# Packed rows instead of one gather per step in the third message pass of a four-layer graph network

## The edit

Pass three gathers the 782 packed columns too. Their tables are worked out in pass two, in the free end of `X`, with limits for both passes; the row indices replace the weights' table before pass three. SyncE relays pass three and brings `x` back part by part as its last slots are used. VectorE adds the scores of a group column by column, each at a slot from a register.

```diff
@@ SyncE
+            def part_back(c):
+                sp.dma_start(X[:, c * UN:c * UN + UN, :], x_dram[...]).then_inc(sem(f"x_back{c in X_LATE:d}"), 16)
+            def last_row(c):
+                low, high = c * UN * D // W, min(SLOTS - 1, -(-(c + 1) * UN * D // W) - 1)
+                return max(r for r in range(LT - SLOTS, LT) if low <= r % SLOTS <= high)
+            def rows_relayed(q):
+                behind, frees = (BATCH, LB) if q == 1 else (1, LB - RINGS)
+                for n in range(LB + behind):
+                    if n < LB:
+                        row_batch_in(sp, q, n)
+                        sp.sem_inc(sem("rows_landed"), 1)
+                    m = n - behind
+                    if not 0 <= m < frees:
+                        continue
+                    if m % GR == 0:
+                        ends = ends_at_batch(q, m, min(GR, frees - m))
+                    sp.wait_ge(sem("used"), ends[m % GR])
+                    if m < LB - RINGS:
+                        sp.sem_inc(sem("rows_free"), 1)
+                    if q == 1:
+                        for c in range(OUTER - 1):
+                            if last_row(c) // BATCH == m:
+                                part_back(c)
...
-            x_back(1)
+            part_back(OUTER - 1)
+            rows_relayed(1)
...
@@ GpSimd
-            for q in range(2):
+            pool.wait_ge(sem("table_stored"), 16 * OUTER * 2)
+            gathers(0)
+            for q in (1, 2):
                 pool.wait_ge(sem("table_stored"), 16 * OUTER * (q + 2))
-                gathers(q)
-            pool.wait_ge(sem("table_stored"), 16 * OUTER * 4)
-            gathers_of_rows()
+                gathers_of_rows(q)
...
@@ TensorE, scored_sums
+                        first = i * SLOTS + h * GR
+                        slot = slots_at(mybir.EngineType.PE, first, min(GR, S_REAL - first))
                         for k in range(GR):
-                            sum_step(1, i, h * GR + k)
+                            sum_of_row(1, i, h * GR + k, slot, None)
...
@@ VectorE, softmax_sums (pass two)
+                            if k == 5:
+                                row_tables(i * 2 + h)
+                                pack_rows(i * 2 + h)
...
@@ VectorE, leaky_exponents (pass three)
-                ring_in(1, i, h)
+                first = i * SLOTS + h * GR
+                n = min(GR, S_REAL - first)
+                slot = slots_at(mybir.EngineType.DVE, first, n)
+                dve.wait_ge(sem("rows_landed"), needs_at(mybir.EngineType.DVE, 1, (first + n) // BATCH - 1, 1)[0])
...
-                chain(tt(tg, tg, ring[:, h % 2 * GR:h % 2 * GR + GR, AUX2], ALU.add))
+                for k in range(n):
+                    ins = tt(tg[:, k:k + 1], tg[:, k:k + 1], blk(ring, slot[k], AUX2, AUX2 + 1), ALU.add)
+                chain(ins)
...
@@ VectorE, scored_sums (pass three)
-                            if k == 6:
-                                row_tables(i * 2 + h)
-                                pack_rows(i * 2 + h)
```

More of the change, by code:

```diff
@@ L132, in gnn_program @@
         slot_row = misc[0:1, 0:S].bitcast(I32)
-        need_row = misc[32:33, D + P:D + P + S_REAL // BATCH].bitcast(I32)
-        end_row = misc[32:33, S - 2 * P:S].bitcast(I32)
-        assert D + P + S_REAL // BATCH <= S - 2 * P
+        needs = S_REAL // BATCH
+        need_row = misc[32:33, D + P:D + P + 2 * needs].bitcast(I32)
+        end_row = misc[96:97, 0:4 * P].bitcast(I32)
+        assert D + P + 2 * needs <= S
         vT = onehot[:, :, :].rearrange("p k e -> p (k e)")[:, 0:UN * D].rearrange("p (k d) -> p k d", k=UN)
@@ L154, in gnn_program @@
         blocks_dram = nc.dram_tensor("blocks_dram", [1, S], I32, kind="Internal").ap()
-        ends_dram = nc.dram_tensor("ends_dram", [2, P], I32, kind="Internal").ap()
+        ends_dram = nc.dram_tensor("ends_dram", [4, P], I32, kind="Internal").ap()
         x_dram = nc.dram_tensor("x_dram", [NB * P, D], F32, kind="Internal").ap()
@@ L200, in gnn_program @@
         assert RSW % 2 == 0 and RSW // 2 + GR * P // 2 <= RING * W
[L201 to L204, removed]
+        pack_blk_i = row_src[:, 0:S_REAL]
+        pack_a, pack_b = (x_flat[:, NB * D - n * S_REAL:NB * D - (n - 1) * S_REAL] for n in (2, 1))
+        pack_a_i, pack_b_i = pack_a.bitcast(I32), pack_b.bitcast(I32)
+        assert 2 * S_REAL <= UN * D and SLOTS * W + 2 * P <= (NB - UN) * D
+        row_limit, row_ends, row_ends_i = coef[:, 0, 0:2], coef[:, 0, 2:4], coef[:, 0, 4:8].bitcast(I32)
         hots = onehot[:, 0:HOTS, :]
@@ L296, in blocks_at, with slots_at, needs_at, ends_at_batch @@
                 skip_runtime_bounds_check_because="set-up clamps the steps' blocks to NB - 1")[1]
-        def slots_at(first, n):
+        def slots_at(engine, first, n):
             return nc.values_load_multi_w_load_instructions(
-                slot_row[0:1, first:first + n], engines=(mybir.EngineType.PE,), min_val=0, max_val=SLOTS - 1,
+                slot_row[0:1, first:first + n], engines=(engine,), min_val=0, max_val=SLOTS - 1,
                 skip_runtime_bounds_check_because="a row's number less a multiple of SLOTS")[1]
-        def needs_at(first, n):
+        def needs_at(engine, q, first, n):
+            at = (q - 1) * needs + first
             return nc.values_load_multi_w_load_instructions(
-                need_row[0:1, first:first + n], engines=(mybir.EngineType.PE,), min_val=1, max_val=LB)[1]
-        def ends_at_batch(first, n):
+                need_row[0:1, at:at + n], engines=(engine,), min_val=(q - 1) * LB + 1, max_val=q * LB)[1]
+        def ends_at_batch(q, first, n):
+            at = (q - 1) * 2 * P + first
             return nc.values_load_multi_w_load_instructions(
-                end_row[0:1, first:first + n], engines=(mybir.EngineType.SP,), min_val=SLOTS + base(2) + 1,
-                max_val=SLOTS + base(2) + S_REAL)[1]
+                end_row[0:1, at:at + n], engines=(mybir.EngineType.SP,), min_val=SLOTS + base(q) + 1,
+                max_val=SLOTS + base(q) + S_REAL)[1]
         def base(q):
@@ L371, in batch_in, with rows_in_batch, row_batch_in @@
             eng.wait_ge(sem(f"batch_in{j}"), 16 * BATCH * (q * batch_turns(j) + i + ahead + 1))
-        def row_batch_in(eng, n):
-            j, rows = n % RINGS, BATCH if n < LB - 1 else LAST_ROWS
-            eng.wait_ge(sem(f"batch_in{j}"), 16 * (BATCH * (2 * batch_turns(j) + n // RINGS) + rows))
+        def rows_in_batch(n):
+            return BATCH if n < LB - 1 else LAST_ROWS
+        def row_batch_in(eng, q, n):
+            j = n % RINGS
+            before = BATCH * batch_turns(j) + (q - 1) * sum(rows_in_batch(m) for m in range(j, LB, RINGS))
+            eng.wait_ge(sem(f"batch_in{j}"), 16 * (before + BATCH * (n // RINGS) + rows_in_batch(n)))
         def blk(t, b, lo=0, hi=D):
@@ L448, in keep_x @@
                              X[:, c * UN:c * UN + UN, :]).then_inc(sem("x_kept"), 16)
+            def part_back(c):
+                sp.dma_start(X[:, c * UN:c * UN + UN, :], x_dram[c * UN * P:(c + 1) * UN * P, :].rearrange("(b p) d -> p b d", p=P)
+                             ).then_inc(sem(f"x_back{c in X_LATE:d}"), 16)
             def x_back(q):
@@ L455, in x_back @@
                         sp.wait_ge(sem("used"), base(q + 1) + min(slots if c + 2 < OUTER else SLOTS, S_REAL - S + SLOTS))
-                    sp.dma_start(X[:, c * UN:c * UN + UN, :], x_dram[c * UN * P:(c + 1) * UN * P, :].rearrange("(b p) d -> p b d", p=P)
-                                 ).then_inc(sem(f"x_back{c in X_LATE:d}"), 16)
+                    part_back(c)
[19 more added lines that the diff above has]
+                            if last_row(c) // BATCH == m:
+                                part_back(c)
             sp.wait_ge(sem("rows_out"), 16 * EC)
@@ L485, in _ @@
                 sp.dma_start(wide[name], row.to_broadcast([P, D])).then_inc(sem("vectors_in"), 16)
+            sp.wait_ge(sem("steps_out"), 16 * (EC + 2))
+            sp.wait_ge(sem("row_tables"), 1)
+            sp.dma_start(pack_blk_i, blocks_dram[:, 0:S_REAL].to_broadcast([P, S_REAL])).then_inc(sem("steps_out"), 16)
+            sp.wait_ge(sem("row_tables"), 2)
+            with nc.allow_non_contiguous_dma(reason="four columns"):
+                sp.dma_start(ends_dram.rearrange("j p -> p j"), row_ends_i).then_inc(sem("steps_out"), 16)
+            sp.wait_ge(sem("steps_out"), 16 * (EC + 4))
+            sp.dma_start(end_row, ends_dram.rearrange("(o j) p -> o (j p)", o=1)).then_inc(sem("steps_out"), 16)
+            sp.wait_ge(sem("row_tables"), 4)
             x_back(0)
@@ L494, in _ @@
                 store_part(c)
[L495 to L501, removed]
-            x_back(1)
+            sp.wait_ge(sem("steps_out"), 16 * (EC + 5))
+            sp.wait_ge(sem("x_kept"), 16 * OUTER * 2)
+            part_back(OUTER - 1)
+            rows_relayed(1)
             for c in range(OUTER):
@@ L510, in _ @@
                 store_part(c, A)
```

(49 more changed lines are left out.)

## What the kernel has to compute

```python
h = input @ W                                  # 6250 x 256
score_src, score_dst = h @ a1, h @ a2
edge_e = exp(-leaky_relu(score_src[src] + score_dst[dst], 0.2))
e_rowsum = segment_sum(edge_e, src, num_segments=N)
h_prime = segment_sum(edge_e[:, None] * h[dst], src, num_segments=N) / e_rowsum[:, None]
return elu(h_prime)                            # the fourth layer: segment_sum(feat[src], dst) / degree, two products
```

## Baseline

| | before |
|---|---|
| median of 3 runs (lowest to highest) | 4773.09 us (4772.56 to 4774.3) |
| profiled execution, time and span | 4773.54 us, span 4771.7 us |
| busy PE, DVE, ACT, POOL | 3099.2, 3192.1, 1784.6, 3116.8 us |
| gathers of passes two and three, L563 | 1660, 949 ns each |
| gathers of pass four, L575 | 782, 946 ns each |
| granted TensorE clock, mean | 0.811 of full |

### One profiled run, no edit

One profiled execution on the slowest core, in us unless ns is written; L12 is line 12 of the kernel. 1 busy time (PEld: TensorE's weight loads), 2 busy tenths in 40 slices (PEclk: granted clock), 3 DMA queues, 4 the chain that ended last, 5 costly groups with the idle time before them and its releaser, 6 DMA issues. The chain is left out here.

```text
span 4771.7 us, 57785 instructions
## 1 busy us (share of the span) xinstructions
PE 3099.2 (65%) x11120; PEld 2135.7 (45%) x11120; DVE 3192.1 (67%) x10167; ACT 1784.6 (37%) x4211; POOL 3116.8 (65%) x3289
## 2 busy tenths in 40 slices
PE   2888888886454665656655566655665766666675
PEld 1556566664333333334334443434443544444454
DVE  8999999998865666666677555655557544554455
ACT  5555555556762333333335433333336300000000
POOL 2777777773007777777741777777774377777776
PEclk7999999987776777777777888887887887877877
DMA  5444545442143334343434554554554544344444
GB/s 175 137 133 133 133 133 133 131 134 62 51 130 106 107 106 107 106 107 107 107 112 137 134 139 130 134 133 132 131 134 131 159 114 115 106 115 114 114 107 139
DMA packets 288789, 581.07 MB, mean 122 GB/s; under 512 B 62723, under 2 KB 170240, under 8 KB 288450
## 3 DMA queue, kind: packets, MB, share of 16 engines
q0 software_dynamic: 157152, 434.37, 34.5%
q1 hardware_dynamic: 98960, 107.71, 7.2%
q10 hardware_dynamic: 32338, 35.30, 2.7%
HBM read 525.04 MB, written 52.10 MB: 121 GB/s over the span
## 5 line engine op out<-in xcount | busy, mean ns | idle before, releaser
L563 POOL DMA_INDIRECT X<-table,src_tab x1660 | 1575.4, 949 | 886.1 <-issue 461.8
L701 PE MATMUL psum<-X,onehot 128*128 128x259 f32 x3320 | 1157.9, 490 | 487.5 <-ACT onehot L848 340.6
L1374 DVE SCALAR_TENSOR_TENSOR A<-A,psum 128x259 f32 x1660 | 701.8, 423 | 595.7 <-PE psum L692 402.0
L701 PEld LDWEIGHTS psum<-X,onehot 128*128 128x128 f32 x3320 | 712.6, 237 | 758.6 <-ACT onehot L848 525.9
L553 POOL DMA_INDIRECT X<-table,src_tab x832 | 794.7, 955 | 328.8 <-issue 237.3
L575 POOL DMA_INDIRECT X<-table,w_tab x782 | 740.1, 946 | 361.5 <-issue 237.0
L848 ACT ACTIVATE onehot<-G,zero_col,ecols 128x128 f32<-128x128 bf16 x1660 | 687.3, 481 | 645.8 <-PE psum L701 520.1
L1374 DVE SCALAR_TENSOR_TENSOR A<-A,same_tab,psum 128x259 f32 x1620 | 775.7, 479 | 113.1 <-PE psum L701 12.8
L692 PE MATMUL psum<-X,onehot 128*128 x1660 | 570.9, 498 | 324.6 <-SPq L516 133.5
L710 PE MATMUL psum<-H,G 128*128 x1664 | 566.7, 427 | 194.4 <-DVE G L1464 184.3
L692 PEld LDWEIGHTS psum<-X,onehot 128*128 128x128 f32 x1660 | 383.0, 246 | 486.2 <-issue 419.0
(11 more groups left out here) (420 smaller groups left out, 3215.6 us busy)
## 6 DMA issues: line engine op xcount, KB each, us to landing
X<-table,src_tab POOLq DMA_INDIRECT x2492, 2.8
plain<-rows_dram ACTq DMA_DIRECT2D x168, 160.0 KB, 3.3
plain<-rows_dram SPq DMA_DIRECT2D x104, 256.0 KB
table<-H SPq DMA_DIRECT2D x21, 906.5 KB, 6.0
x_dram<-X SPq DMA_DIRECT2D x21, 896.0 KB, 4.1
X<-x_dram SPq DMA_DIRECT2D x14, 896.0 KB, 5.2
X<-table,w_tab POOLq DMA_INDIRECT x782, 2.8
table<-A SPq DMA_DIRECT2D x7, 906.5 KB, 7.1
```

The lines of the kernel that those rows point to most:

```text
L563: pool.indirect_dma_start(ring[:, s % SLOTS, :], None, table, bass.IndirectOffsetOnAxis(src_tab[:, s:s + 1], 0)).then_inc(sem(f"batch_in{s ...
L701: pe.matmul(psum[:, k % ACC_BANKS, 0:W], hots[:, k % HOTS, :], ring[:, k, :], start=True, stop=True).then_inc(sem("used"), 1)
L1374: stt(total, total, same, psum[:, t % ACC_BANKS, 0:W], ALU.mult, ALU.add).then_inc(sem("sum_added"), 1)
```

## Expected

The prediction took GpSimd's issuing of gathers to bound pass three, before and narrowly after the change. From 4773 us, less 60 for gathers, plus 6 for late groups and 3 for x, it forecast 4722 us, range 4708 to 4765.

## On the chip

The kernel now needs 0.63% less time.

| | before | after |
|---|---|---|
| median (lowest to highest) | 4772.83 us (4771.99 to 4774.3) | 4742.7 us (4740.34 to 4745.8) |
| profiled execution: time, span | 4773.54, 4771.7 us | 4740.34, 4738.5 us |
| groups of 20 steps in pass three, mean | 25.15 us | 23.89 us |
| mean granted TensorE clock | 0.811 | 0.814 |

The changed kernel takes 30.1 us less; the ratio of the times is 0.9937, 95% interval 0.9925 to 0.9949. The two profiled executions, from which all that follows is read, lie 33.2 us apart.

A forecast was written before the change was run, and what follows sets the result against it.

The forecast's parts named there:

- The gathers' part of the forecast: Pass three, GpSimd: 48 of 830 gathers removed at 1.25 us each, 60 us saved while gathers stay the limit.
- VectorE's added work: Pass three, per group: 3.6 us more for 20 one-column additions, 1.3 us for slot registers; 4.9 x 41 = 201 us.
- 49 us to spare: Pass three: VectorE's 201 us of additions and register loads fit into 250 us, so gathers still set the pace, narrowly.
- the 250 us that VectorE was said to have to give: Pass three: 290 - 60 us of VectorE's waiting for rows, plus about 20 us of packing that leaves the pass.
- Six microseconds had been allowed for late groups: Pass three: 6 us added for groups where VectorE is late, as groups need 15 or 20 rows at a time.
- That pass two would take over the packing: Pass two: packing adds at most 2 to 3 us a group against a wait of 6.1 us, so nothing lost.
- The rival named beforehand: Pass three: register-addressed columns cost 0.3 us, VectorE adds 312 us against 250, kernel ends about 4784 us; slower given 0.09.
- The 3 us forecast for the last part of `x` coming back later: Behind pass three: one more part of x comes back only after the last sum, 3 us added.

## Looking back

### Why the prediction was right in direction and too large in size

In the third of the kernel's message passes, 830 gathers, one per step, were replaced by 782 packed ones. The gathers' part of the forecast was right. With 48 of 830 gathers of pass three gone, and each still 1.25 us, the gathers of the pass came to stand 60 us closer together. The kernel was forecast to take 4722 us and took 4742.7, a gain of 30.1 us where 51 were forecast. The time lies in the stated range, 4708 to 4765 us, but the range was not drawn for what happened: what the forecast said of VectorE did not hold.

**The main cause of the missing 21 us is that VectorE's loop over 20 steps, at 23.89 us, had become longer than the 23.6 us that the gathers of these steps take.** The forecast held that VectorE's added work would fit with 49 us to spare, so that the gathers would keep the pace. This is the step that failed. The added work was sized well in sum, 4.9 us a group forecast and about 4.8 measured, but by luck: 20 one-column additions cost 2.8 us more than the one they replace, where 3.6 were taken, and the register loads 1.9 us, where 1.3 were. Not in the sum was that VectorE's wait for TensorE's sums would grow too, from 1.7 to 3.5 us a group. That makes 6.6 x 41 = 271 us against the 250 us that VectorE was said to have to give. And 16.6 us of those were the wait for the first rows of the pass, which no later group can use. The 49 us to spare had been only 1.2 us a group. VectorE stopped waiting for rows (7.1 us a group before, none after the first three groups) and fell behind them. The gathers ran on over the ring of 40 slots, so their pace hid this, apart from 4.5 us in which the ring held them. It showed at the end of the pass. From its last gather to the last group's scores it was 37.9 us (3591.3 to 3629.2) instead of 19.6, as the line of VectorE's reductions before the change shows, whose last starts at 3663.7 us, against a last gather at 3644.2:

```profile
L1937 DVE TENSOR_REDUCE ecols<-psum x42: 205/221/222, 2629.1 to 3663.7; 128x20 f32<-128x60 f32 x42
```

The gap until pass four could gather grew by 19.6 us. With the additions and the load of slots taken out, the kernel took 4722.65 us, 20 less, and VectorE waited for rows again, 4.5 us a group. With the load left in and 19 of 20 additions out, it took 4720.36 us. Both runs leave gathered scores out of the exponents. So, with the load in place, it is the additions that carry the loop past 23.6 us. The load taken out alone was not tried; it is 1.4 of the 1.9 us (the other 0.5 stays without it), and by 23.89 - 1.4 = 22.5 us, an estimate, that might have been enough as well. Of the growth of the wait for TensorE's sums, two thirds stay without the additions (2.9 us a group). Its cause is open: TensorE's own new load of slot registers, 1.38 us a group, was in every run of the changed kernel.

Six microseconds had been allowed for late groups; the 4.5 of the ring and the 19.6 of the gap are 24.

**That pass two would take over the packing (VectorE's steps that work out the packed indices) at no cost was wrong** by 10.2 us, because only VectorE's waiting was looked at, not what the packing does to the gathers. 5.2 us are gathers that take up to 1.8 us instead of 0.95, mostly while a packing step runs. The timeline after (GpSimd and VectorE) shows two:

```profile
1719.58 1.02 DVE L2045 TENSOR_TENSOR X<-X 128x830 int32<-128x830 int32 x1
1719.65 1.77 POOL L595 DMA_INDIRECT X<-table,src_tab  x1 [0.30 <-issue]
1720.64 0.59 DVE L2046 TENSOR_SCALAR X<-X 128x830 int32<-128x830 int32 x1
1721.73 0.95 POOL L595 DMA_INDIRECT X<-table,src_tab  x1 [0.30 <-issue]
...
1872.28 0.58 DVE L2059 TENSOR_SCALAR X<-X 128x826 int32<-128x826 int32 x1
1872.90 1.02 DVE L2060 TENSOR_TENSOR X<-X 128x826 f32<-128x826 f32 x1
...
1873.29 1.45 POOL L595 DMA_INDIRECT X<-table,src_tab  x1 [0.30 <-issue]
```

The second gather overlaps a `TENSOR_TENSOR` step alone. Ten gathers of pass two started while a packing step over 782 to 830 columns was running and had more than 0.13 us to go. Each of them ended 0.81 to 0.82 us after that step, whether it was a `TENSOR_TENSOR`, a `SCALAR_TENSOR_TENSOR` or a `TENSOR_SCALAR`, and together they lost 4.8 us. Gathers that had started before the step took 0.94 to 1.02 us. The Trainium skill, "SBUF — State Buffer", section "Who interferes with whom", says that VectorE's `tensor_scalar` in a two-port mode shuts GpSimd out of a shared port pair until it ends if it was first, and it infers that `tensor_tensor` leaves descriptor generation alone. The trace agrees on the first: beside the `TENSOR_SCALAR` at 1846.51 us the gather took 1.34 us. It differs on the second: 1.45 us beside the `TENSOR_TENSOR` at 1872.90 us.

Before the change the gathers of pass three had been lengthened by 5.6 us, so the balance is near nothing, but it is not the same cost moved. Only 1.8 us of the 5.6 stood beside packing steps. Another 3.3 stood beside VectorE's 0.38 us one-hot steps, which are still in the pass; why they lengthen gathers less after the change, 0.7 us, is open. No run here isolates any of this.

The other 5.0 us are one gather that had to wait. The table of row ends for both passes, one transfer of SyncE, is stored as 512 pieces of four bytes, and around that store gathered rows landed after 10.4 us instead of 2.7. Stored as 128 pieces of 16 bytes, the kernel took 4738.38 us, 4.3 less, and the wait was gone.

**The rival named beforehand was half right.** It said that a register-addressed column would cost 0.3 us and eat the saving. It costs 0.14 us (20 in 2.84 us), less than the 0.19 taken, and the saving was not eaten. That VectorE's loop would rule instead of the gathers is nevertheless what happened. Once the loop is that long, the direction reverses quickly: doing the 20 additions a second time (1.5 us) made a group 1.13 us longer and the kernel 45 us slower, 4787.91 us in a single run, more than before the change.

The 3 us forecast for the last part of `x` coming back later can be at most the 2.5 us of the gap that stayed when additions and load were out; it was not tried by itself.

### What to carry to other kernels

When work is taken from the engine that sets the pace, compare the new period of that engine with the whole loop of each engine that follows it, its waits for third engines included; a reserve of 5% of the period, 1.2 us in a group here, was none. A deep ring, of 40 slots here, hides a lagging consumer until the pass ends, so look at the gap behind the last producer and not only at the producer's pace. Twenty one-column additions were free where 5.6 us of wait stayed in a group beside them (4772.48 against 4772.96 us) and, together with other work, cost some 22 us once the wait was used up (4742.7 against 4720.36 us without 19 of them).

### What was not expected of the hardware

- A one-column addition at an address from a register took 0.142 us in a row of 20 (2.84 us), with one register instruction of 0.07 us for each; the same 20 at fixed slots, or at a register's slot visited a second time, without that instruction, 1.5 us, 0.076 us each.
- Loading 20 registers took VectorE's queue 1.57 us, in front of work that it could not start; TensorE's took 1.38 us.
- A gather issued while VectorE ran a packing step over some 800 columns ended 0.81 to 0.82 us after that step and not 0.95 us after its own start (up to 1.77 us), beside a `TENSOR_TENSOR` too; one that had started before the step took 0.94 to 1.02 us.
- Around a 2 KB store in 512 pieces of 4 bytes gathered rows landed after 10.4 us instead of 2.7; with 128 pieces of 16 bytes, the rows whose landing is on record took 2.7 to 2.8 us. In the kernel before, whose store had 256 pieces of 4 bytes, the longest took 8.5 us.
